# High halves of nine tables routed through PSUM in a DLRM tower, two MLP stages moved in the order

## The diff under test

For each hot table TensorE multiplies the high half with an identity into the two banks of gram_ps (two matmuls of 512 columns), and VectorE subtracts that PSUM copy instead of the half in SBUF. ScalarE casts the tables one step further ahead. The 36-column selector becomes a 128x128 identity in fp32r. The memset of gram_ps goes. The ids of the hot tables are loaded as 64 rows instead of 128, and VectorE zeroes the other 64. MLP stage M1 moves from after look-up H2 to before it, and M5 from after H6 to before it.

```diff
+HOT_IDS_P = 64
 STEPS = [
-    "G0 S0 Q0 H0 M0 Q1 Q2 H1 G1 W0 Q3 H2 W1 M1 Q4 M2 W2 H3 W3".split(),
-    "G0 M3 Q0 H4 W4 M4 D0 E0 Q1 Q2 H5 W5 G1 Q3 H6 M5 Q4 H7 H8 M6".split(),
+    "G0 S0 Q0 H0 M0 Q1 Q2 H1 G1 W0 Q3 M1 H2 W1 Q4 M2 W2 H3 W3".split(),
+    "G0 M3 Q0 H4 W4 M4 D0 E0 Q1 Q2 H5 W5 G1 Q3 M5 H6 Q4 H7 H8 M6".split(),
 ]
...
+        def in_banks(table):
+            return table.rearrange("p (a j) d -> p a (j d)", a=2)
...
-            nc.gpsimd.dma_start(hot_ids_sb[:, :], hot_ids).then_inc(hot_ids_loaded, 16)
+            nc.gpsimd.dma_start(hot_ids_sb[0:HOT_IDS_P, :], hot_ids).then_inc(hot_ids_loaded, 16)
...
             split_hi(0)
+            split_hi(1)
             for step, n in [(x[0], int(x[1:])) for x in FIRST_STEPS]:
                 if step == "H":
-                    if n + 1 < HOT:
-                        split_hi(n + 1)
+                    if n + 2 < HOT:
+                        split_hi(n + 2)
                     hot_copy(0, n, 0)
...
             def split_lo(k):
-                dve.wait_ge(hi_split, k + 1)
-                lower(raw_tables[k], table_hi[:, k], table_lo[:, k]).then_inc(lo_split, 1)
+                dve.wait_ge(hi_placed, k + 1)
+                nc.vector.tensor_tensor(in_banks(table_lo[:, k]), in_banks(raw_tables[k]), gram_ps[0:HOT_P, :, :],
+                                        ALU.subtract).then_inc(lo_split, 1)
...
-            nc.vector.memset(gram_ps[:, :, :], 0.0).then_inc(banks_zeroed, 1)
+            nc.vector.memset(hot_ids_sb[HOT_IDS_P:P, :].bitcast(F32), 0.0).then_inc(rest_zeroed, 1)
             dve.wait_ge(const_loaded, 16 * 2)
-            nc.vector.tensor_copy(selector[:, :], identity_sb[:, 0:PAIR_ROWS]).then_inc(selector_ready, 1)
+            nc.vector.tensor_copy(identity_r[:, :], identity_sb[:, :]).then_inc(selector_ready, 1)
...
+            def place_hi(k):
+                pe.wait_ge(hi_split, k + 1)
+                if k >= 1:
+                    pe.wait_ge(lo_split, k)
+                for a in range(2):
+                    last = nc.tensor.matmul(gram_ps[:, a, :], identity_r[0:HOT_P, :], in_banks(table_hi[:, k])[:, a, :],
+                                            start=True, stop=True)
+                last.then_inc(hi_placed, 1)
...
             broadcast_ids(0)
+            place_hi(0)
...
                 if step == "H":
+                    if n + 1 < HOT:
+                        place_hi(n + 1)
                     look_up(0, n)
```

More of the change, by code:

```diff
@@ L138, in dlrm_tower @@
         hot_ids_sb = sb("hot_ids_sb", [P, PAIR * GROUP], F32R)
-        selector = sb("selector", [P, PAIR_ROWS], F32R)
+        identity_r = sb("identity_r", [P, P], F32R)
         row_numbers_sb = sb("row_numbers_sb", [HOT_P, HOT_STEPS], F32)
@@ L198, in dlrm_tower @@
         selector_ready = sem("selector_ready")
+        rest_zeroed = sem("rest_zeroed")
         hot_ids_ready = sem("hot_ids_ready")
@@ L202, in dlrm_tower @@
         hot_copied = sem("hot_copied")
-        banks_zeroed = sem("banks_zeroed")
+        hi_placed = sem("hi_placed")
         weights_hi = sem("weights_hi")
@@ L659, in broadcast_ids @@
                 nc.tensor.matmul(hot_ids_ps[0:HOT_P, :],
-                                 selector[:, pair:pair + 1].to_broadcast([P, HOT_P]), hot_ids_sb[:, :],
+                                 identity_r[:, pair:pair + 1].to_broadcast([P, HOT_P]), hot_ids_sb[:, :],
                                  start=True, stop=True).then_inc(hot_ids_ready, 1)
+            def place_hi(k):
[6 more added lines that the diff above has]
+                last.then_inc(hi_placed, 1)
             def look_up(g, n):
@@ L828, in _ @@
             pe.wait_ge(hot_ids_loaded, 16)
+            pe.wait_ge(rest_zeroed, 1)
             broadcast_ids(0)
+            place_hi(0)
             for _ in range(FIRST_WARM_PRODUCTS):
-                nc.tensor.matmul(transpose_ps[0:HOT_P, 0].rearrange("p i d -> p (i d)"), selector[:, 0:1].to_broadcast([P, HOT_P]),
+                nc.tensor.matmul(transpose_ps[0:HOT_P, 0].rearrange("p i d -> p (i d)"), identity_r[:, 0:1].to_broadcast([P, HOT_P]),
                                  hot_ids_sb[:, :], start=True, stop=True)
@@ L840, in _ @@
                     spread_next_ids()
-            pe.wait_ge(banks_zeroed, 1)
             group(0, 0, STEPS, first=True)
@@ L890 @@
         late[:, k:k + HALF, k - 1] = 1
-    hot_ids = np.zeros((P, PAIR * GROUP), np.int32)
+    hot_ids = np.zeros((HOT_IDS_P, PAIR * GROUP), np.int32)
     hot_ids[:PAIR_ROWS] = a["ids"].T[HOT_TABLES].reshape(HOT, GROUPS, GROUP).transpose(1, 0, 2).reshape(PAIR_ROWS, PAIR * GROUP)
```

## The program it belongs to

```python
e = jnp.stack([tbl_f[ids[:, f]] for f in range(26)], axis=1)          # 2048 x 26 x 128
combined = jnp.concatenate([dense[:, None, :], e], axis=1)            # 2048 x 27 x 128
inter = jnp.einsum('bnd,bmd->bnm', combined, combined)[:, triu_i, triu_j]   # 351 pairs
h = jnp.concatenate([dense, inter, dense], axis=1)                    # 607 wide
h = jnp.maximum(h @ W_top1 + b_top1, 0.0)                             # 512
h = jnp.maximum(h @ W_top2 + b_top2, 0.0)                             # 256
y = h @ W_top3                                                        # 1
```

## Baseline

| | before |
|---|---|
| time, median of 3 runs | 542.77 us (542.58 to 546.24) |
| profiled execution: its time, its span | 542.45 us, 540.6 us |
| granted TensorE clock, mean | 0.826 |
| TensorE busy | 377.5 us, 70% |
| VectorE busy | 262.9 us, 49% |
| GpSimd busy | 266.6 us, 49% |
| ScalarE busy | 168.1 us, 31% |

### One profiled run, no edit

How to read it: one execution, slowest core, us unless ns; L and a number is a source line. 1 busy time by engine, 2 the same in 40 slices (tenths; PEclk the granted TensorE clock), 3 DMA queues, 4 the chain that set the end, 5 groups by cost and what they waited for, 6 DMA issues and landing times.

```text
span 540.6 us, 13545 instructions
## 1 busy us (share of the span) xinstructions
PE 377.5 (70%) x6208; PEld 339.7 (63%) x6208; DVE 262.9 (49%) x206; ACT 168.1 (31%) x248; POOL 266.6 (49%) x277
## 2 busy tenths in 40 slices
PE   4423375676858495876958596876858596887887
PEld 3322364565748485876848485875848486886876
DVE  5511593655645464554735464554645455554322
ACT  2210342342304242232414233231413333253432
POOL 6777357555454547454554547454554646410000
PEclk9765597776879898796969788796969789699799
DMA  8942121222211231112211231112211231101010
GB/s 207 250 114 53 30 74 45 75 59 76 63 39 36 56 99 45 35 47 69 70 40 30 55 100 45 34 47 65 69 35 36 59 98 41 32 17 64 2 43 24
DMA packets 18985, 33.51 MB, mean 62 GB/s; under 512 B 5834, under 2 KB 11666, under 8 KB 18930
## 3 DMA queue, kind: packets, MB, share of 16 engines
q0 software_dynamic: 8848, 18.11, 12.9%
q1 hardware_dynamic: 10082, 14.55, 9.3%
HBM read 28.96 MB, written 3.68 MB: 60 GB/s over the span
## 4 chain that ended last, share of the span: by engine, by line
PE 58%; issue 22%; DVE 9%; another core or an unknown queue 6%; ACT 3%; DMA 2%; SPq 0%; DVEq 0%
PE hot_ps L684 13%; PE gram_ps L714 13%; PE mlp_ps L684 11%; DVE one_hot L538 5%; PE transpose_ps L650 5%; PE mlp_ps L720 4%; PE mlp_ps L721 4%; PE mlp_ps L722 4%; PE hot_ids_ps L659 2%; DVE table_lo L549 1%; DVE units L527 1%; DMA row_numbers_sb<-row_numbers 1%; ACT scratch L420 1%; PE mlp_ps L761 1%
## 5 line engine op out<-in xcount | busy, mean ns | idle before, releaser
L390 POOL DMA_INDIRECT rows<-table,ids_sb x272 | 265.7, 977 | 207.3 <-PE transpose_ps L650 130.4
L538 DVE TENSOR_TENSOR one_hot<-hot_ids_ps,row_numbers_sb 125x2048 fp32r<-125x2048 f32 x72 | 165.1, 2294 | 194.8 <-PE hot_ids_ps L659 129.2
L714 PE MATMUL gram_ps<-embed_t 128*27 128x27 f32 x4096 | 76.1, 205 | 104.8 <-issue 100.2
L714 PEld LDWEIGHTS gram_ps<-embed_t 128*27 128x27 f32 x4096 | 58.3, 117 | 125.1 <-issue 120.0
L684 PE MATMUL hot_ps<-one_hot,table_hi 125*128 125x256 f32 x320 | 97.9, 332 | 14.9 <-issue 14.9
L684 PE MATMUL hot_ps<-one_hot,table_lo 125*128 125x256 f32 x320 | 93.0, 318 | 0.6 <-issue 0.6
L684 PEld LDWEIGHTS hot_ps<-one_hot,table_hi 125*128 125x128 f32 x320 | 74.8, 234 | 16.3 <-issue 16.3
L684 PEld LDWEIGHTS hot_ps<-one_hot,table_lo 125*128 125x128 f32 x320 | 73.8, 231 | 1.0 <-issue 0.8
L684 PE MATMUL mlp_ps<-one_hot,table_hi 125*128 125x256 f32 x256 | 67.5, 300 | 9.2 <-issue 3.1
L684 PE MATMUL mlp_ps<-one_hot,table_lo 125*128 125x256 f32 x256 | 64.9, 289 | 0.0
L527 DVE COPY_PREDICATED units<-late_sb,gram_ps 128x208 f32<-128x208 int32 x32 | 35.1, 1096 | 50.4 <-ACT units L455 50.2
(11 more groups left out here) (80 smaller groups left out, 392.0 us busy)
## 6 DMA issues: line engine op xcount, KB each, us to landing
rows<-table,ids_sb POOLq DMA_INDIRECT x272
embed_t<-table SPq DMA_DIRECT2D x8, 448.0 KB
bounce<-units SPq DMA_DIRECT2D x8, 448.0 KB
scratch<-bounce SPq DMA_DIRECT2D x7, 378.0 KB
dense_sb<-dense_t SPq DMA_DIRECT2D x8, 128.0 KB
scratch<-w SPq DMA_DIRECT2D x1, 512.0 KB
units<-w_units SPq DMA_DIRECT2D x2, 252.0 KB
scratch<-table SPq DMA_DIRECT2D x1, 448.0 KB
```

The costliest lines, as they stand in the source:

```text
L390: nc.gpsimd.indirect_dma_start(rows[:, t2, f - 1, :], None, tables[table], bass.IndirectOffsetOnAxis(ids_sb[:, tile, table:table + 1], 0)) ...
L538: nc.vector.tensor_tensor(one_hot[:, k % RING], ids.to_broadcast([HOT_P, HOT_STEPS, GROUP]), row_numbers_sb[:, :, None].to_broadcast([HOT_ ...
L714: last = nc.tensor.matmul(gram_ps[32 * s:32 * s + N, r % 2, q * N:(q + 1) * N], embed_t[:, slot, b, :], embed_t[:, slot, b, :], start=True ...
```

## A guess before measuring

The prediction took a VectorE and TensorE loop to set the pace in the opening, about 78 us, and TensorE afterwards. It summed 542.8 + 3.5 - 0.5 - 4.5 to about 541 us, range 531 to 551 us.

## Timing with the edit

The edit cost 1.2% of the run time.

The changed kernel took 547.99 us (median of 10 runs, 546.50 to 550.55) against 542.61 us for the kernel before beside it (10 runs, 536.85 to 546.24). The ratio is 1.0122, with a 95% interval of 1.0089 to 1.0155: slower by 0.9 to 1.6%. The forecast was 541 us.

The account below looks back on a forecast made before the run.

Parts of the forecast that it names:

- The idle times that the prediction took "as they are": Opening: two long VectorE idle times, 11.46 and 16.86 us, put to no engine by the trace, were taken as unchanged.
- The rival named in the prediction: Opening: every TensorE completion added before a low half lengthens the idle times, about 550 us; slower by over 1% had chance 0.28.
- The term for the placing matmuls, 3 to 4 us: Opening: two matmuls cost TensorE 1.0 to 1.6 us per table, exposed for some three tables behind the last long idle time.
- The 0.5 us for the earlier casts, the smaller load and the dropped memset: Opening: earlier casts, smaller id load and dropped memset give back perhaps 0.5 us in all.
- The gain of 4.5 us in the groups: Groups: most of the odd look-ups' 5.8 us waits for M1 and M5 copies go, some returning in Gram products.

## Looking back

### Why the prediction was wrong

The change made the kernel slower, by 1.22% (0.89 to 1.55%), because its opening became longer: the first Gram product was copied at 84.39 instead of 80.86 us. In three profiles with the changed opening that copy came at 83.78 to 85.23 us, in two with the opening of before at 77.68 and 80.86 us; the means are 5.2 us apart, about the 5.4 us between the median times. With the opening changed alone, in the old order of the MLP stages, the kernel was slower by 1.72% (0.69 to 2.75%).

- **The idle times that the prediction took "as they are" were the failing step.** It saw two idle times of VectorE, 11.46 and 16.86 us, that the trace puts to no engine, and set them aside as constant. They were waits for TensorE's completions, which reached the other engines late: the fourth look-up of the kernel before ran by 31.3 us and was copied at 59.49 us, the second of the changed kernel ran by 17.3 us and was copied at 54.94 us. They changed with the change: the long ones were now 18.63 and 10.93 us, earlier and with fewer look-ups done. When the last long wait ended, the kernel before had five look-ups behind it at 59.49 us, the changed one three at 54.94 us. Six look-ups instead of four then took 24.75 instead of 17.47 us; less the 4.55 us of the earlier start, that is 2.7 us, and the first Gram product itself took 0.8 us longer: together the 3.5 us.
- **That gathers (GpSimd's indirect DMAs) delay the completions is shown, by one run and its trace.** With the gathers for the second 128 rows held back until five look-ups were done, completions came 3.1 us after the last gather, while the loads of tables and weights still ran; they stayed prompt while there was no gather, and were late again 7 us after the gathers had restarted, long after the loads. Whether GpSimd's issuing does it or the transfers that it starts is not separated.
- **Why the changed opening comes off worse is only partly shown.** A likely cause is the operand in PSUM. A gather that began in the middle of a subtraction of two SBUF operands was held up until 0.8 us behind the subtraction's end (one from 13.22 to 15.00 us, beside a subtraction until 14.17 us). Where that happened before 14 us the first look-up was copied by 17.3 us (five profiles); in the four profiles with the PSUM operand alone nothing held up a gather until then, and the copy came at 27.0 to 34.7 us. The Trainium skill ("SBUF — State Buffer", section "SBUF: two separate sides") says that a VectorE instruction with two SBUF inputs, if it starts first, locks a GpSimd instruction that reads SBUF out of a port pair for its whole length; the stretched gathers agree, and beside the subtractions from PSUM in the openings there are none. That TensorE's completions profit is not on that page.

  In time, over all chips, 30 of 63 executions of the kernel before lay under 546 us, and none of 20 of the changed kernel with either order of the MLP stages. With only this operand put back, wait and matmuls kept, the loss was 0.44% (-0.02 to 0.91%) beside 1.05% (0.49 to 1.60%) for the change on the same chip. But those intervals overlap, and the one profile of that run had no gather held up and its first look-up copied only at 36.3 us. Two of the five profiles with an early first look-up still had the first Gram product only at 85.1 and 85.9 us. Subtracting a second time from SBUF did not restore the time (five of six runs took 556.8 to 558.5 us), and a break at 15.4 us did not bring an early completion. So the operand is not proved to be the cause, and what else is at work stays open.
- **The rival named in the prediction, that a completion in front of a low half lengthens the idle times, to 550 us,** came near the measured time, but as a cost of its own it was not found: a low half that waited for the completion of a tiny matmul left the kernel at 0.9969 (0.9929 to 1.0009) of the time before.
- **The term for the placing matmuls, 3 to 4 us, was near the opening's loss by luck.** It was to show behind the last long idle time, and there a look-up took 4.1 us with them and 4.4 us without. A table's two matmuls took 0.70 us at the higher clock and 1.19 us at the lower, not 1.0 to 1.6 us, and in front the idle TensorE, 26.9 us in one piece, had room for them. With the matmuls done but nobody waiting and the SBUF operand, the loss was 0.54% (0.06 to 1.01%), new order included, so that they cost something elsewhere is not excluded. The 0.5 us for the earlier casts, the smaller load and the dropped memset does not show: the first look-up had run by 14.4 us, before by 13.1 us.
- **The gain of 4.5 us in the groups did not come.** The waits of TensorE on the shared bank, 5.8 us, did disappear. But with the new order alone the ratio was 1.0073 (1.0028 to 1.0118), with medians of all runs of 547.3 and 546.6 us. Part of the time went back at the clock. M5, brought forward, now runs at a granted clock of 0.50 behind the Gram product, the lower level of 1.2 GHz (0.21 instead of 0.12 us from matmul to matmul in one group that was laid beside the other), and the look-up behind it at 0.99. Before, the look-up stood there and its first nine matmuls ran at the lower level, M5 at the higher. TensorE's groups by line for five groups, second MLP layer and even look-ups, before and then after (count | busy us, mean ns | idle):

```profile
L684 PE MATMUL hot_ps<-one_hot,table_hi 125*128 125x256 f32 x200 | 61.9, 335 | 0.0
...
L720 PE MATMUL mlp_ps<-hidden_hi,w_hi 128*128 128x256 f32 x40 | 11.3, 282 | 0.0
```

```profile
L705 PE MATMUL hot_ps<-one_hot,table_hi 125*128 125x256 f32 x200 | 53.0, 300 | 1.6 <-issue 1.6
...
L741 PE MATMUL mlp_ps<-hidden_hi,w_hi 128*128 128x256 f32 x40 | 14.7, 366 | 0.0
```

  The mean of a look-up matmul fell from 335 to 300 ns and that of the second layer rose from 282 to 366 ns; over all 3,854 matmuls of these five groups TensorE's busy time rose from 227.9 to 234.0 us. In four profiles in the old order it was 226.7 to 230.8 us, in seven in the new order 230.3 to 234.0 us: on average 2.6 us more, where 5.2 us of waits had gone. The rest is not traced. The Gram products kept their 98 us of idle time. In the profiled pair the groups were 3.8 us longer (409.2 instead of 405.4 us), but that is chance: the kernel before has the shortest of the eleven, and the average is 409.6 us both over the four in the old order and over the seven in the new. So no gain and no loss of the order shows in the profiled groups, within their spread of 405 to 413 us.

### What to carry to other kernels

An idle time that a trace puts to no engine is not a constant: find which semaphore it waits for, and when the work behind that semaphore had run, before counting it as fixed. Where GpSimd issues indirect DMAs back to back, a wait for TensorE may cost far more than the matmul in front of it, and a change that lets the gathers run more smoothly may lengthen it. Compare one pair of profiles with others of the same code before putting a difference of a few us to the change. A wait removed from one engine is a gain only if the next stretch does not run at a lower clock in its place.

### What the runs showed of the hardware

TensorE's completions can reach ScalarE, VectorE and GpSimd 28.1 us (kernel before) to 37.6 us (changed kernel) after the records show the matmul as run, and then all three go on together (in the changed kernel at 54.94, 54.94 and 55.22 us). They were late while gathers of 0.95 us were issued every 1.25 us, though single ones got through (29.66, 32.54, 39.46 and 45.76 us in the changed kernel). The rest came 3 to 6 us after the last gather (3.1 us in the changed kernel with the gathers held, 6.0 us in it as it is, 4.7 us in the kernel before, 2.8 us with the new order alone).

TensorE's own issue slows down under the same gathers. In the kernel before, with the gathers for the second 128 rows to wait for five look-ups (they waited only 1.4 us), a Gram product of 128 matmuls took from 43.5 to 79.0 us, and its last 43 matmuls came in 0.8 us, 4.6 us after the last gather; with no gather in the 5 us before it a product took 1.7 us (the changed kernel with the same edit, 91.28 to 92.99 us). In the groups it looks alike: at 276.7 to 284.9 us of the changed kernel TensorE issued about 15 of its Gram matmuls in 8.2 us, while ten gathers in a row ended at 283.1 us, and then 87 in 1.3 us. So the 98 us of idle time in the Gram products may have this cause. No run was made to test it, and what lies between GpSimd and TensorE is not shown.

A gather that begins in the middle of a VectorE subtraction of two SBUF operands ends 0.8 us behind the subtraction (1.78 us instead of 0.95 us at 13.22 us of the kernel before). Beside a subtraction with one operand in PSUM it took 0.94 us (at 12.94 us of the changed kernel).
